# Row sums of the narrow cross attentions: GpSimd adds two halves of the main keys' exponentials, VectorE sums 56 columns instead of 112

## The edit

GpSimd gets a new instruction at the beginning of each step, which waits for the exponential of that step and adds columns 16 to 71 and columns 72 to 127 of it into a new double-buffered tile of 56 columns. VectorE sums the 16 other columns first, then waits for that tile and sums its 56 columns.

```diff
+        FOLD = (S2 - DCA) // 2
+        folds = sb(k, ctx, "folds", [P, 2, 4, H2, FOLD])
...
                     v.wait_ge(sem["exped"], n)
-                    for seg, (s0, s1) in enumerate(SEG):
-                        total = v.tensor_reduce(rsum[:, 0, m % 4, seg, :, :], prob[:, m % 4, :, :, s0:s1], AX, ALU.add)
-                    total.then_inc(sem["summed"], 1)
+                    v.tensor_reduce(rsum[:, 0, m % 4, 1, :, :], prob[:, m % 4, :, :, 0:DCA], AX, ALU.add)
+                    v.wait_ge(sem["folded"], n)
+                    v.tensor_reduce(rsum[:, 0, m % 4, 0, :, :], folds[:, m % 2, :, :, :], AX, ALU.add).then_inc(sem["summed"], 1)
...
+            def fold(n):
+                g.wait_ge(sem["exped"], n + 1)
+                if n >= 2:
+                    g.wait_ge(sem["summed"], n - 1)
+                g.tensor_tensor(folds[:, n % 2, :, :, :], prob[:, n % 4, :, :, DCA:DCA + FOLD], prob[:, n % 4, :, :, DCA + FOLD:S2], ALU.add).then_inc(sem["folded"], 1)
+
             def step(n):
+                if within(n, 0, B):
+                    fold(n)
                 if within(n, 1, B + 1):
                     m = n - 1
                     g.wait_ge(sem["recip"], n)
```

More of the change, by code:

```diff
@@ L1390, in cross_attention_narrow @@
         sem = semaphores(nc, ctx, k.prefix, "projected_half merged_keys merged merged_bias merged_out copied projected biased squared tallied logged inverse widened scaled ready out_bias "
-                                            "zeroed valued v_main v_copied q_spread scored maxed shifted exped summed recip normed "
+                                            "zeroed valued v_main v_copied q_spread scored maxed shifted exped folded summed recip normed "
                                             "turned turned_read mixed mixed_read out_proj added biased_x" + PackedNorm.SEMS)
```

## What the kernel has to compute

```python
B, S, D, S2, DCA, H, HD = 32, 64, 256, 128, 16, 16, 16
# x + _L1_xattn_ref(_layernorm(x), ctx, ...)
def _attn(q, k, v):
    s = einsum('bhqd,bhkd->bhqk', q, k) * HD ** -0.5
    p = softmax(s, axis=-1)
    return einsum('bhqk,bhkd->bhqd', p, v)
q = _ln((x @ Wq + bq).reshape(b, s1, H, HD), qn_w, qn_b)
k, v         = ...   # from the 112 main context rows, k through _ln
k_dca, v_dca = ...   # from the 16 other context rows, k_dca through _ln
ctx = _attn(q, k, v) + _attn(q, k_dca, v_dca)
return ctx @ Wo + bo
```

## Baseline

| what | value |
|---|---|
| median of 3 runs | 3065.69 us (3065.61 to 3072.91) |
| the profiled execution's own time | 3077.68 us |
| its span | 3075.9 us, 51163 instructions |
| TensorE matmul (PE) busy | 2728.7 us, 89% |
| VectorE (DVE) busy | 1893.7 us, 62% |
| ScalarE (ACT) busy | 1383.5 us, 45% |
| GpSimd (POOL) busy | 1025.0 us, 33% |
| first to last score of layer 1, 2, 3 | 884.1 to 1050.5, 1569.6 to 1735.7, 2074.3 to 2241.0 us |

### Profiler output for the unedited kernel

One profiled execution on the slowest core, in us unless ns is written; L12 is line 12 of the kernel. 1 busy time (PEld: TensorE's weight loads), 2 busy tenths in 40 slices (PEclk: granted clock), 3 DMA queues, 4 the chain that ended last, 5 costly groups with the idle time before them and its releaser, 6 DMA issues. The chain is left out here.

```text
span 3075.9 us, 51163 instructions
## 1 busy us (share of the span) xinstructions
PE 2728.7 (89%) x19364; PEld 1712.7 (56%) x19364; DVE 1893.7 (62%) x2524; ACT 1383.5 (45%) x2652; POOL 1025.0 (33%) x868
## 2 busy tenths in 40 slices
PE   7999987999989888889989875678988898899899
PEld 5999953466646647433346532235643555554687
DVE  3666646222268737334468688768854899996433
ACT  3333344121256646222257554546667666653123
POOL 1222200133135422000036400015610899991462
PEclk9999999999999999999999987889999999999999
DMA  4000005111200000200000000000010111213124
GB/s 157 21 27 20 17 7 182 57 45 45 76 23 2 23 1 2 86 1 0 9 14 2 15 0 0 0 22 2 2 42 37 59 69 71 81 47 113 61 88 148
DMA packets 77016, 128.94 MB, mean 42 GB/s; under 512 B 12112, under 2 KB 54736, under 8 KB 76304
## 3 DMA queue, kind: packets, MB, share of 16 engines
q1 hardware_dynamic: 67888, 101.78, 9.9%
q0 software_dynamic: 8928, 24.39, 2.5%
HBM read 107.40 MB, written 18.74 MB: 41 GB/s over the span
## 5 line engine op out<-in xcount | busy, mean ns | idle before, releaser
L3456 POOL TENSOR_TENSOR h<-ssm_u,ss_bc 128x1024 f32<-128x1024 f32 x88 | 205.8, 2359 | 0.0
L3419 ACT ACTIVATE ssm_p_h<-ss_delta,ss_decay 128x256 f32<-128x256 f32 x352 | 146.6, 464 | 125.2 <-DVE ctxT L3493 84.1
L3366 PE MATMUL ssm_p_y<-ctxT,ident 128*128 128x512 f32 x412 | 187.6, 595 | 0.0
L684 POOL TENSOR_TENSOR xw_prob<-xw_prob,xw_rsum 128x512 f32<-128x512 f32 x64 | 65.2, 1039 | 259.2 <-DVE xw_rsum L633 259.2
L3488 DVE TENSOR_TENSOR_SCAN ssm_p_h<-ssm_p_h,h 128x1024 f32<-128x1024 f32 x64 | 145.8, 2279 | 8.6 <-ACT ssm_p_h L3419 6.8
L3446 POOL TENSOR_TENSOR ctxT<-ctxT,ss_bc 128x1024 f32<-128x1024 f32 x50 | 117.5, 2359 | 20.1 <-DVE ctxT L3486 20.1
L3366 PEld LDWEIGHTS ssm_p_y<-ctxT,ident 128*128 128x128 f32 x412 | 76.5, 192 | 79.6 <-issue 78.5
L515 PE MATMUL xw_p_q<-h,xw_m_h 128*128 (+1 forms) x1024 | 119.3, 278 | 1.3 <-PEq L60 1.3
L515 PEld LDWEIGHTS xw_p_q<-h,xw_m_h 128*128 128x128 f32 x1024 | 116.3, 193 | 7.0 <-issue 7.0
L3350 PE MATMUL ssm_p_h<-ssm_b_diagonal,ssm_uT 128*128 128x128 f32 x640 | 83.7, 286 | 39.7 <-DVE ctxT L3493 20.1
L523 PE MATMUL xw_p_q<-xw_u,xw_vo_h 128*128 128x128 f32 x1024 | 117.1, 275 | 1.2 <-ACT xw_u L587 1.2
(11 more groups left out here) (868 smaller groups left out, 7147.5 us busy)
## 6 DMA issues: line engine op xcount, KB each, us to landing
ss_bc<-ss_bc_rows SPq DMA_DIRECT2D x24, 896.0 KB, 4.3
xw_ctx_rows<-in_ctx_rows SPq DMA_DIRECT2D x32, 256.0 KB, 2.6
ss_bc<-ss_bc_rows SPq DMA_DIRECT2D x8, 768.0 KB, 4.1
L3f_rows<-L3f_rows_out SPq DMA_DIRECT2D x16, 384.0 KB, 4.0
L0f_wg<-in_L_ffn_gate SPq DMA_DIRECT2D x9, 512.0 KB, 9.7
L0f_wu<-in_L_ffn_up SPq DMA_DIRECT2D x9, 512.0 KB, 9.7
L0f_wd<-in_L_ffn_down SPq DMA_DIRECT2D x9, 512.0 KB, 9.7
L0f_rows<-L0f_rows_out SPq DMA_DIRECT2D x16, 256.0 KB, 4.0
```

Of the source, the lines that this page charges most:

```text
L684: g.tensor_tensor(prob[:, n % 2, part, :], prob[:, n % 2, part, :], bcast(rsum[:, 1, part], 2, S2), ALU.mult).then_inc(sem["normed"], 1)
L3366: mm = pe.matmul(p_y[:, 2 * half:2 * half + 2, :].rearrange("p e t -> p (e t)"), k.ident[:, :], weighed[n % RING_W][:, ts(half, CH)], star ...
L3419: i = act.activation(out[:, ts(e, CT)], delta[:, e, ts(c, CT)], ACT.Exp, scale=decay[:, E4 * s + e:E4 * s + e + 1])
L3456: g.tensor_tensor(tiles(drive[n % RING]), u[:, c % 2, :, :], bcast(bcs[:, row_b(s), :], 1, E4), ALU.mult).then_inc(sem["driven_g"], 1)
```

## Timing with the edit

The edit cost 1.8% of the run time.

The changed kernel takes 3125.18 us (median of 4 runs, 3124.58 to 3126.25) against 3069.11 us for the kernel before, timed beside it: slower, ratio 1.0176 with a 95% interval of 1.0164 to 1.0188, or 56 us by the medians. The profiled execution's span grew from 3075.9 to 3124.4 us, by 48.5 us.

The account below looks back on a forecast made before the run. The prediction took a ring of engines issuing in program order to bound the narrow cross attentions. 32 us of delayed spread queries less 11 us of VectorE relief gave net 21 us slower, 3086 us, range 3052 to 3112 us.

Parts of the forecast that it names:

- scores would wait for spread queries held back by the exponential: Narrow cross attentions: GpSimd's scaling and spread query wait for the step's exponential; an ordinary step falls short by 0.35 us.
- The place: Nine steps per layer with an affine between scaling and spread query: 1.2 us each reaches the end, 32 us in all.
- the 3.6 us: Steps with an affine between scaling and spread query: greatest delay reaching TensorE, given a slack of 0.36 us.
- The delay of 3.98 us: GpSimd's scaling, in the step read from the profile, would start at 1656.13 instead of 1652.15.
- VectorE's relief in the late steps: Eight late steps per layer: VectorE's shorter sum saves 0.47 us each, 11 us over 24 steps.
- The price of the addition: GpSimd, each step: adding 448 elements takes 0.93 us, 90 us over 96 steps.
- the forecast 7 net: Layer 2's part of the net over three layers, 21 us slower: 32 us of delay against 11 us of relief.
- The strongest way to the other side: VectorE ends the wait in most steps; half of its 45 us arrives, giving 3043 us; chance of faster 0.19.

## Review

### Why the prediction was right in direction and wrong in size

The main cause: the addition stands in GpSimd's queue behind the wait for the exponential and ahead of the scaling, the affine and the spread query, and so lies on a ring of dependencies through all engines that spans two steps: a score gives an exponential, behind which GpSimd spreads the query of the score two steps on. Kept with the same instructions, but with the affine and the spread query moved ahead of the addition, the kernel took 3058.25 us instead of 3125.18 us. With the wait for the exponential put alone into the kernel before, it was 0.24% slower; with an addition of the same size alone, at the same place, it took the time of before (ratio 0.9998); and with both, VectorE's sum unchanged, it was 1.66% slower, against 1.76% for the whole change.

How the two become so dear together can be read from one ring of the trace after, between scores 13 and 15 of layer 2, 11.94 us. It consists of 5.04 us from the score to its exponential, 1.15 us to the start of the addition, 1.09 us of addition, 2.00 us of scaling, 1.99 us of affine and 0.67 us to the score. Before, the same two scores lay 11.26 us apart. Without its 1.09 us the ring would be an estimated 10.85 us, inside that: the wait alone uses the slack and costs nothing there (11.04 us was measured for this pair with it). The addition then overshoots by 0.68 us. That is a threshold, and in the steady steps neither half of the change passes it alone.

Point by point:

- That scores would wait for spread queries held back by the exponential was right: TensorE's matmuls waited 19.9 us in 18 steps of layer 2, against 1.8 us in one.
- The place was half right, and its price came out by luck. A delay was forecast in the nine steps with an affine of each layer: up to 3.6 us, of which a third, 1.2 us, was guessed to stay. In the 21 steady steps of layer 2 the loss was 6.8 us over seven groups of three steps with one affine each, 0.97 us per affine on average, from 0.3 us gained to 2.2 us lost. But the 3.6 us were read from the wrong step. The delay of 3.98 us behind them is that of a step without an affine. In the step with the affine, before the change, the scaling started when the exponential was nearly done:

```profile
1646.79 1.07 ACT L1737 ACTIVATE L2x_prob<-L2x_prob 128x1024 f32<-128x1024 f32 x1
...
1647.58 2.04 POOL L1892 TENSOR_TENSOR L2x_prob<-L2x_prob,L2x_rsum 128x896 f32<-128x896 f32 x2 [2.96 <-DVE L2x_rsum L1829]
```

  The exponential ends at 1647.86, so the wait delays this scaling by 0.28 us, less than the slack of 0.36 us ahead of the score, and the wait with 0.93 us of addition by 1.21 us. That leaves an estimated 0.85 us for TensorE, without a guessed third, and agrees with the wait alone costing next to nothing in the steady steps (0.5 us in 21).
- The opening was mis-sized. It had two of those nine steps in the sum, 2.4 us per layer, and its first six steps lost 7.9 us in layer 2 (8.4 and 7.5 us in layers 1 and 3). There the spread query had been ready long before, and the new order made score 2 begin 2.75 us behind the exponential's end instead of 0.10 us; the granted clock of the six steps was then 0.84 instead of 0.95. An estimate of the clock's part: in layer 1 these steps took 32.24 us at 0.95 with an addition alone at the end of GpSimd's step and 35.29 us at 0.81 with it alone at the head, while in layers 2 and 3, at 0.95 in both, the two kernels agree within 0.11 us; so some 3 of the 7.9 us. With the wait alone the opening lost 4.0 us in layer 2 and 3.2 and 0.9 us in the others, so a third of it needs no addition.
- VectorE's relief in the late steps is the step that failed outright. 11 us of gain was counted, 3.7 us per layer. With the short sum alone, the addition and its wait left out, a gain is real: 3060.98 us, 8.1 us faster. But in the changed kernel the last four steps of layer 2 took 20.36 us instead of 17.53 us, since the ring, and no longer VectorE, ended them. A gain and a delay on two paths were added, as though both paths ended the step; only the longer one does. Of the 2.8 us lost there 1.8 us is the ring: layer 3 took 19.29 us in place of 17.52 us at nearly the same granted clock (0.91 and 0.90). The other 1.1 us goes with a clock of 0.86 in layer 2.
- The price of the addition was estimated as 0.93 us from the scaling on the same engine, whose second operand is a broadcast. It took 1.13 us. The Trainium skill, GPSIMD Engine Reference, section 3.1 (Elementwise, side-by-side cycle accounting), gives about 2.6 cycles per element for two inputs and in section 1 a GpSimd clock of 1.2 GHz, an estimate of 0.97 us for 448 elements before the fixed part. This trace agrees, since 1.13 us less an estimated fixed part of 0.18 us (by a straight line through the 0.398 and 1.684 us of the scaling) leaves 0.95 us. On a ring, 0.2 us more per two steps count, but they are not the main error.

Summed for layer 2, 7.9 + 6.8 + 2.8 us, 17.5 us, stand in place of the forecast 7 net, and the three layers hold 51.6 us. The strongest way to the other side, that half of VectorE's 45 us arrives, did not come: 8 us is what its saving is worth here with nothing else changed. With the addition behind the spread query 10.8 us less than before was measured; that order was not run without the change, so how much of the 10.8 us is the order's own stays open.

The whole change (1.0164 to 1.0188) and wait and addition without the short sum (1.0149 to 1.0183) cannot be told apart by their times. The last four steps of layer 2, 20.36 us there and 19.28 us here, do not tell them apart either: the whole change took 19.29 us in its layer 3, at a granted clock of 0.91, and wait and addition took 20.42 us in its layer 1, at 0.84. Why the clock fell further in one layer than in another stays open.

### What to carry to other kernels

An engine with idle time is no free place for work: the same 1.13 us per step cost nothing where GpSimd's queue waited for nothing new, and behind a wait which held back what another engine needed some 40 us over 96 steps, on top of the wait's own 8.5 us. Before moving work to such an engine, list what stands behind the new wait in its queue, follow each of those instructions to its consumer, and put the ones that are needed soonest ahead of the wait. Measure slack over the whole ring, over as many steps as it spans, since a wait that is free can still use up the slack that the next microsecond would have needed.

### What the runs showed of the hardware

The first addition of layer 2 took 2.05 us and not 1.13 us. It began at 1592.96, while VectorE's addition of the output bias to x ran from 1592.74 to 1594.02, and ended 0.99 us after that. With an addition alone at the end of GpSimd's step the order of the two was the other way round: the addition began at 1563.13 and took 1.13 us, and VectorE's instruction began at 1563.95 and took 1.40 us instead of 1.28 us. Layers 1 and 3 show the same times in both kernels. The Trainium skill, SBUF — State Buffer, section Who interferes with whom, says that GpSimd shares a port pair with VectorE, that a VectorE tensor_scalar can run in a two-port mode that needs this pair, and that whichever issues first then holds the pair for the whole instruction while the other blocks. The trace agrees in that the one that began first kept its time, and in that the excess of 0.92 us is near the 1.06 us that the two had in common; in the other order the excess was only 0.12 us for 0.31 us in common, and in which mode VectorE ran no row shows.

TensorE's clock moves single stretches by as much as the change does. The last four steps of a layer took 17.53 us at a granted clock of 0.90 in the kernel before, and 16.02 us at 1.00 in layer 1 of the kernel with an addition alone at the head of GpSimd's step, where the instructions of TensorE and VectorE are the same.
